# Transformer tower on one core: one-hot rows for three couples, the last couple written out, idle products in TensorE's waits

## The edit

Only three couples get one-hot rows; couple 3 has its position and type rows gathered. The one-hot rows are made couple by couple. phi is squared before the first embedding, and clearing the second half of the slots goes to ACT. TensorE's projection of a couple is split: the main products go first and wait for one eviction less, the quads come after the second attention product. In the loop the output projection stands ahead of the next couple's transposes, and DVE adds the attention before it takes the other statistics. The last couple and the end are written out, with banks 0 to 3 and the buffers of yn for the last couple's router rows, another order, and half of the slot copies of couples 6 and 7 on DVE. Products of the identity whose result nobody reads are put into TensorE's program in the fill and at the end.

```diff
+FIRST = 3
...
+        LAST = NC - 1
+        def router_rows(c):
+            return yn if c == LAST else xn
+        def router_rows_t(c):
+            return yn_t if c == LAST else xn_t
+        def router_bank(c):
+            return psum[:, 0 if c == LAST else MB, 0:3 * S]
+        def logit_bank(c):
+            return psum[:, 1, 0:S] if c == LAST else psum[:, MB, 3 * S:4 * S]
+        def dispatch_bank(c):
+            return psum[:, 3, 0:P] if c == LAST else psum[:, NBK, 3 * S:4 * S]
+        def slot_bank(c):
+            return psum[:, 2 if c == LAST else MB, 0:KT1 * P]
+        def slot_block(c, j, e):
+            part = slot_bank(c)[DB * j:DB * (j + 1)].rearrange("p (k j n e) -> p j e k n", k=KT1, j=J, e=2)
+            return slots_t[DB * e:DB * (e + 1), :, :, B * e + J * c + j], part[:, j, e]
...
+            def keep_busy(bank, cols, times=1):
+                for _ in range(times):
+                    mm(psum[:, bank, 0:cols], ident, ident.unsqueeze(1).to_broadcast([P, cols // P, P]), True, True)
...
+            def project_mains(c):
+                pe.wait_ge(xat_ready, c + 1)
+                if c > 0:
+                    pe.wait_ge(squared, 6 * c - 1)
...
             def project_quads(c):
-                pe.wait_ge(xat_ready, c + 1)
                 if c > 0:
                     pe.wait_ge(squared, 6 * c)
...
+            position_rows(0)
+            position_rows(1)
...
+            pe.wait_ge(emb_used, 1)
+            position_rows(2)
+            keep_busy(3, 4 * P, 3)
             turn_xa(0)
-            pe.wait_ge(pos_read, NB)
-            project_quads(0)
+            pe.wait_ge(pos_read, 2)
             project_mains(0)
             project_rests(0)
+            pe.wait_ge(pos_read, 3)
+            project_quads(0)
             project_pads(0)
             scores(0, 0)
...
+            for c in range(LAST):
+                scores(c, 1)
+                if c > 0:
+                    project_out(c - 1)
+                turn_xa(c + 1)
+                scores(c, 2)
+                weigh(c, 0)
+                if c > 1:
+                    turn_dispatch(c - 2)
+                project_mains(c + 1)
+                if c > 1:
+                    slots(c - 2)
+                project_rests(c + 1)
+                weigh(c, 1)
+                project_quads(c + 1)
+                project_pads(c + 1)
...
+            scores(LAST, 1)
+            project_out(LAST - 1)
+            scores(LAST, 2)
+            weigh(LAST, 0)
+            weigh(LAST, 1)
+            turn_y(LAST, 0)
+            turn_y(LAST, 1)
+            turn_dispatch(LAST - 2)
+            slots(LAST - 2)
+            turn_yn(LAST)
+            project_out(LAST)
+            turn_xn(LAST - 1)
+            logits(LAST - 1)
+            keep_busy(3, 4 * P)
+            turn_dispatch(LAST - 1)
+            slots(LAST - 1)
+            turn_xn(LAST)
+            keep_busy(3, 2 * P)
+            logits(LAST)
+            keep_busy(0, 4 * P, 2)
+            turn_dispatch(LAST)
+            slots(LAST)
+            keep_busy(0, 2 * P)
...
+            mask_scores(LAST, 2, 0)
+            mask_scores(LAST, 2, 1)
+            variances(None, None, LAST - 1)
+            dve.sem_inc(var_ready, 1)
+            normalise_y(LAST)
+            finish_norms(LAST, None, LAST - 1)
+            centre_router(LAST - 1)
+            variances(None, None, LAST)
+            dve.sem_inc(var_ready, 1)
+            dispatch_max(LAST - 1)
+            dispatch_norm(LAST - 1)
+            finish_norms(NC, None, LAST)
+            centre_router(LAST)
+            for c in (LAST - 1, LAST):
+                if c == LAST:
+                    dispatch_max(c)
+                    dispatch_norm(c)
+                dve.wait_ge(xs_full, c + 1)
+                for e in range(2):
+                    dve.tensor_copy(*slot_block(c, 1, e)).then_inc(slots_ready, 1)
```

More of the change, by code:

```diff
@@ L108, in tower_kernel @@
         assert end <= LATE, end
-        assert J * NB * S <= 2 * J * D + 3 * S
         at = EARLY_SLOT * SLOT + 3 * 8 * S
-        one_hot = [ring[:, at:at + J * NB * S], late[:, W1C + 2 * J * D:W1C + 2 * J * D + J * NB * S]]
-        assert J * NB * S <= 3 * 2 * S + 3 * S
+        one_hot = [ring[:, at:at + J * FIRST * S], late[:, W1C + 2 * J * D:W1C + 2 * J * D + J * FIRST * S]]
+        assert J * FIRST * S <= min(3 * 2 * S + 3 * S, J * D + 3 * S)
         probs = probs.rearrange("p (r g e m) -> p r g e m", r=3, g=4, e=2)
@@ L240, in landed @@
         def landed(k):
-            return 16 * J * (k // NB)
+            return 16 * J * ((k - FIRST) // NB + 1)
         def chain_columns(c):
@@ L384, in _ @@
                 gather_tok(k)
-            gather_tok(NB)
             pool.wait_ge(pt_stored, 16)
+            gather_pos_type(3)
+            gather_tok(4)
             pool.wait_ge(norm_loaded, 32)
@@ L406, in half, with turn_rows @@
                 return slice(DB * j, DB * (j + 1))
-            def turn_rows(rows, bank):
+            def keep_busy(bank, cols, times=1):
+                for _ in range(times):
+                    mm(psum[:, bank, 0:cols], ident, ident.unsqueeze(1).to_broadcast([P, cols // P, P]), True, True)
+            def turn_rows(rows, to):
                 flat = rows.rearrange("p j d -> p (j d)")
                 for k in range(3):
-                    ins = turn(pe, psum[:, bank, k * S:(k + 1) * S], flat[:, k * P:(k + 1) * P], P)
+                    ins = turn(pe, to[:, k * S:(k + 1) * S], flat[:, k * P:(k + 1) * P], P)
                 return ins
@@ L417, in turn_xa @@
                     pe.wait_ge(stashed, c - 2)
-                turn_rows(xa, MB).then_inc(xat_full, 1)
+                turn_rows(xa, psum[:, MB]).then_inc(xat_full, 1)
+            def project_mains(c):
+                pe.wait_ge(xat_ready, c + 1)
+                if c > 0:
+                    pe.wait_ge(squared, 6 * c - 1)
+                for j in range(J):
+                    for n in range(2):
+                        mm(psum[:, j, n * S:(n + 1) * S], w_a[:, j, n * D:n * D + P], xa_t[:, 2 * j, :], n == 0, False)
+                    mm(psum[:, j, 2 * S:2 * S + D], xa_t[:, 2 * j, :], w_a[:, j, 2 * D:3 * D], False, False)
             def project_quads(c):
-                pe.wait_ge(xat_ready, c + 1)
                 if c > 0:
@@ L432, in project_quads @@
                                w_a[:, j, n * D + P + 32 * i:n * D + P + 32 * (i + 1)], xa_t[:, 2 * j, :], n == 0, False)
[L434 to L438, removed]
             def project_rests(c):
@@ L469, in weigh @@
             def weigh(c, j):
-                if c == 0 and j == 0:
+                if c == 0 and j == 1:
                     pe.wait_ge(b1_ready, 1)
@@ L494, in turn_yn @@
                     pe.wait_ge(attended, c)
-                turn_rows(yn, NBK).then_inc(ynt_full, 1)
+                turn_rows(yn, psum[:, NBK]).then_inc(ynt_full, 1)
             def project_out(c):
@@ L507, in turn_xn @@
                 pe.wait_ge(xn_ready, c + 1)
-                if c > 0:
+                if 0 < c < LAST:
                     pe.wait_ge(slots_ready, 4 * c)
-                turn_rows(xn, MB).then_inc(xnt_full, 1)
+                turn_rows(router_rows(c), router_bank(c)).then_inc(xnt_full, 1)
             def logits(c):
@@ L515, in logits @@
                 pe.wait_ge(xnt_ready, c + 1)
+                rows_t = router_rows_t(c)
                 for j in range(J):
-                    mm(psum[:, MB, 3 * S:4 * S], phi_a[:, j, :], xn_t[:, 2 * j, :], j == 0, False)
-                mm(psum[:, MB, 3 * S:4 * S], phi_pad, xn_t[:, 1, :], False, True).then_inc(lt_full, 1)
+                    mm(logit_bank(c), phi_a[:, j, :], rows_t[:, 2 * j, :], j == 0, False)
+                mm(logit_bank(c), phi_pad, rows_t[:, 1, :], False, True).then_inc(lt_full, 1)
             def turn_dispatch(c):
@@ L522, in turn_dispatch @@
                 pe.wait_ge(attended, min(c + 2, NC))
-                turn(pe, psum[:, NBK, 3 * S:4 * S], disp, P).then_inc(dt_full, 1)
+                turn(pe, dispatch_bank(c), disp, P).then_inc(dt_full, 1)
             def slots(c):
@@ L528, in slots @@
                 for k in range(KT1):
-                    ins = mm(psum[:, MB, k * P:(k + 1) * P], xn[:, :, k:D:KT1], disp_t, True, True)
+                    ins = mm(slot_bank(c)[:, k * P:(k + 1) * P], router_rows(c)[:, :, k:D:KT1], disp_t, True, True)
                 ins.then_inc(xs_full, 1)
@@ L539, in _, with position_rows @@
             pe.wait_ge(rows_ready, 1)
[L540 to L546, removed]
+            for k in range(FIRST):
+                for j in range(J):
+                    b = J * k + j
+                    ins = mm(psum[:, XB + k, j * S:(j + 1) * S], ident[0:B, b:b + 1].to_broadcast([B, P]),
+                             id_rows[0:B, 0:S], j == 0, True)
+                ins.then_inc(rows_spread, 1)
+            def position_rows(k):
+                pe.wait_ge(one_hot_ready, 2 * (k + 1))
```

(180 more changed lines are left out.)

14 lines of the change are left out of this document (removed).

## The program it belongs to

```python
# x: 16 rows of 128 ids; D = 192; 12 heads of 16; 64 experts, hidden width 768; all float32
h  = layernorm(tok_table[x1] + pos_table[x1] + type_table[x0]) * gamma + beta   # x1 = mask input, x0 = x
n  = layernorm(h)
q, k = taylor_exp(n @ Wq), taylor_exp(n @ Wk)          # per head: 1, x/2, x(x)x/(4*sqrt2)
y  = causal_linear_attention(q, k, n @ Wv)             # sum(weights * v) / sum(weights)
h  = h + y @ Wo
xn = l2norm(layernorm(h))
lg = xn @ (scale * l2norm(phi))                        # 16 x 128 x 64
d, c = softmax over the 128 tokens, softmax over the 64 experts
xs = einsum('bmd,bmn->bnd', xn, d)                     # one slot of each expert per batch row
ys = gelu(xs @ w1 + b1) @ w2 + b2                      # every expert, weights streamed once
out = h + einsum('bnd,bmn->bmd', ys, c)
```

## The kernel as it stood

| | before |
|---|---|
| median of 3 runs | 318.94 us (318.79 to 320.09) |
| the profiled execution's own time | 319.5 us |
| its span in the trace | 317.8 us |
| PE busy | 256.3 us (81%) |
| DVE busy | 189.5 us (60%) |
| ACT busy | 101.2 us (32%) |
| weights and other DMA | 82.05 MB, mean 258 GB/s |

### One profiled run, no edit

One profiled execution on the slowest core, in us unless ns is written; L12 is line 12 of the kernel. 1 busy time (PEld: TensorE's weight loads), 2 busy tenths in 40 slices (PEclk: granted clock), 3 DMA queues, 4 the chain that ended last, 5 costly groups with the idle time before them and its releaser, 6 DMA issues.

```text
span 317.8 us, 5906 instructions
## 1 busy us (share of the span) xinstructions
PE 256.3 (81%) x2381; PEld 177.7 (56%) x2381; DVE 189.5 (60%) x505; ACT 101.2 (32%) x225; POOL 67.8 (21%) x70
## 2 busy tenths in 40 slices
PE   2956697899999889987487993998989692898886
PEld 2944474667767576755333543875656370286435
DVE  6789666686878668384203365767747280185435
ACT  0200446467585856672314235002020110110110
POOL 5730878688443211011000000000000000000000
PEclk9995779999999999999659999899999999699979
DMA  4963175837591000009807999999999999999926
GB/s 77 269 231 121 12 231 143 314 53 297 152 423 48 2 0 2 3 5 385 354 7 281 415 413 426 411 419 425 406 421 417 410 423 416 412 423 408 384 89 200
DMA packets 21852, 82.05 MB, mean 258 GB/s; under 512 B 2592, under 2 KB 8192, under 8 KB 17728
## 3 DMA queue, kind: packets, MB, share of 16 engines
q1 hardware_dynamic: 17360, 77.78, 61.9%
q0 software_dynamic: 1920, 2.36, 3.6%
q10 hardware_dynamic: 2544, 1.53, 1.8%
HBM read 79.89 MB, written 1.77 MB: 257 GB/s over the span
## 4 chain that ended last, share of the span: by engine, by line
PE 36%; DMA 33%; DVE 12%; ACT 8%; issue 6%; POOL 2%; SPq 1%; POOLq 0%; DVEq 0%; ACTq 0%
PE psum L403 33%; DMA ring<-in_L_ffn_w_dram 31%; PE psum L249 3%; ACT ring L1088 3%; ACT ring L1074 2%; DVE late L727 2%; POOL late L380 2%; DMA late<-in_L_tok_tok_table_dram,late 2%; DVE ring L722 1%; ACT late L1097 1%; DVE late L796 1%; ACT ring L1076 1%; DVE late L911 1%; ACT combine_t L1107 1%; DVE late L999 1%
## 5 line engine op out<-in xcount | busy, mean ns | idle before, releaser
L403 PE MATMUL psum<-late 128*128 128x192 f32 (+3 forms) x432 | 81.8, 340 | 8.2 <-DVE late L970 4.0
L403 PEld LDWEIGHTS psum<-late 128*128 128x128 f32 (+1 forms) x432 | 71.1, 203 | 15.8 <-issue 7.3
L403 PE MATMUL psum<-ring 128*32 128x128 f32 (+5 forms) x912 | 67.5, 334 | 12.2 <-ACT ring L1088 5.4
L403 PEld LDWEIGHTS psum<-ring 128*32 128x32 f32 (+3 forms) x912 | 46.2, 154 | 29.8 <-issue 19.8
L403 PE MATMUL psum<-ring,late 128*32 128x384 f32 (+2 forms) x432 | 45.4, 489 | 1.8 <-ACT late L1175 1.8
L403 PE MATMUL psum<-ring,slots_t 128*32 128x384 f32 x384 | 37.5, 544 | 9.3 <-DMA ring<-in_L_ffn_w_dram 7.9
L988 DVE TENSOR_TENSOR hidden<-hidden,psum 128x384 f32<-128x384 f32 x64 | 35.5, 554 | 9.5 <-PE psum L403 4.4
L722 DVE SCALAR_TENSOR_TENSOR ring<-ring,late 128x512 f32<-128x512 f32 x48 | 31.4, 695 | 11.3 <-ACT ring L1088 10.1
L403 PEld LDWEIGHTS psum<-ring,late 128*32 128x32 f32 (+1 forms) x432 | 21.5, 125 | 21.0 <-issue 21.0
L403 PEld LDWEIGHTS psum<-ring,slots_t 128*32 128x32 f32 x384 | 14.2, 121 | 30.6 <-issue 28.9
L249 PE MATMUL psum<-ident,late 128*128 128x128 f32 x112 | 19.1, 288 | 14.9 <-DVE late L999 5.4
(11 more groups left out here) (109 smaller groups left out, 221.6 us busy)
## 6 DMA issues: line engine op xcount, KB each, us to landing
ring<-in_L_ffn_w_dram SPq DMA_DIRECT2D x59, 1152.0 KB, 11.3
ring<-in_L_ffn_w_dram SPq DMA_DIRECT2D x8, 576.0 KB, 6.2
out_dram<-hidden SPq DMA_DIRECT2D x8, 192.0 KB, 2.1
late<-in_L_ffn_w_dram SPq DMA_DIRECT2D x1, 1152.0 KB, 13.4
late<-in_L_tok_tok_table_dram,late POOLq DMA_INDIRECT x16, 3.4
ring<-in_L_tok_type_table_dram SPq DMA_DIRECT2D x1, 192.0 KB, 3.6
ring<-in_L_attn_Wq_dram ACTq DMA_DIRECT2D x2, 96.0 KB
ring<-in_L_attn_Wk_dram ACTq DMA_DIRECT2D x2, 96.0 KB
```

The lines of the kernel that those rows point to most:

```text
L403: return pe.matmul(to, of, by, start=start, stop=stop, skip_group_check=True)
```

## A guess before measuring

The weights bound the kernel from about 168 us, once the first expert group has used its slots. Fill 4, loop 2 and end 5.5 us make 11.5, cut to 9.5: 309.5 us, between 305 and 314.5.

## On the chip

The kernel now needs 3.8% less time.

The changed kernel takes 307.07 us (median of 4 runs, 306.71 to 308.7) against 318.87 us before in the same comparison: a ratio of 0.9622, 95% interval 0.959 to 0.9654, 11.8 us less. The profiled execution took 307.01 us, its span is 305.3 us; the mean granted clock went from 0.93 to 0.955.

A forecast was written before the change was run, and what follows sets the result against it.

The forecast's parts named there:

- What brings the end of the first expert group forward comes off the end of the kernel: From about 168 us on the weights bound the kernel; their stream waits until the first expert group has used its slots.
- Fill: First projection, 6.61 us: 2.9 us less if idle products keep the clock up, about 1 us from position rows; sum 4 us.
- Loop: Couples' loop: main products wait for one square less, 0.3 us for each of seven couples, 2 us.
- the rest of the loop is TensorE's own work and stays: Couples' loop: apart from the waits for the last squares, nothing was expected to get shorter.
- End: From 154 us, last couple's logits, slots and first group: full clock, shared slot copies and earlier couple 6 work, sum 5.5 us.
- The slot copies shared by two engines: Couples' end: sharing the slot copies gives about 0.6 us.
- The new order: Couples' end: taking couple 6's softmax and slots from ahead of the last output projection gives about 1.5 us.
- The cut from 11.5 to 9.5 us: Whole sum: the clock will hardly stay full in every wait, so 9.5 us are counted on instead of 11.5.
- Slower: Fill: idle products don't lift the clock and cost up to 6.7 us ahead of the first transposes; about 321 us, chance 0.03.

## Review

### Why the prediction was right, and where it was not

The forecast was 309.5 us, from a sum of 11.5 us cut to 9.5; measured were 11.8 us less, 307.07 us. The main cause is TensorE's clock, kept up by idle products (products whose result nobody reads): without them, all else as changed, the kernel took 314.3 us, 7.2 us more, and idle products alone, put into the kernel before, took it from 320.25 to 313.2 us in the same comparison. All else of the change, without idle products, is worth 4.7 us (319.0 to 314.3 us).

**What brings the end of the first expert group forward comes off the end of the kernel.** Right. From the end of the group's first products (those with w1) to the end of the span it takes 149.9 us before, 149.7 us after, and 148.7 to 149.6 us in the six kernels of the experiments, while that end moved between 155.6 and 168.0 us. In the changed kernel two shifts of the clock behind that point, 1.3 us lost and 1.7 us won, nearly cancel (last section).

**Fill, 2.9 us by clock and 1 us by fewer position rows.** Right. The first projection fell from 6.6 to 4.0 us at a clock of 0.92 instead of 0.56. From the first transposes to the first q and k evictions (couple 0) it took 9.16 us before, 5.27 us after and 7.59 us without idle products. Those products thus give 2.3 us. Of the 1.6 us that came without them, 0.9 us are an earlier start of the projection, whose main products wait for the position rows of two couples instead of four. The other 0.7 us are a shorter projection, 5.9 instead of 6.6 us at a clock of 0.67 instead of 0.56 between 27 and 34 us, so clock once more. In the window from 20 to 27 us, without idle products and with TensorE busy 3.77 of 7.00 us, the clock was 0.50 (the level of 1.2 GHz); with them, busy 6.21 us, it was 0.81. That TensorE's clock follows what the engine did before is what the Trainium skill says too, in "TensorE: Matmul & The Clock Gate", Part 1, in these words: "the default state is throttled, and activity releases the throttle." These two windows agree with it. The busy time of one window alone does not tell its clock: between 34 and 41 us the changed kernel was granted 0.59 with TensorE busy 6.63 of 7.00 us.

**Loop, 0.3 us for each of seven couples, since the main products wait for one square less.** The sum, 2 us, was near (2.8 us measured) and the mechanism right: with the quads alone (the projection's products of 32 columns) put back ahead of the main products, the wait for the last squares came back (2.5 us in five couples) and 2.65 us of the gain went, 1.8 us of it in the last four couples. It was not spread evenly. In the first three couples the period hardly changed (13.66, 12.73, 14.75 us before, 13.78, 12.42, 14.77 us after), in the last four it fell from 14.04 to between 13.1 and 13.9 us. The step that failed is that the rest of the loop is TensorE's own work and stays: TensorE now waits 4.6 us in four couples for VectorE's router rows, where it waited 1.5 us in two before.

**End, 5.5 us.** The size was right (3.0 us up to the first group and 2.4 us in it), two terms of it were not. Clock gave about 1.5 us between couple 7's q and k evictions and the group (28.45 us without idle products, 26.90 us with them) and 1.9 us in the group (6.0 to 4.1 us). The slot copies shared by two engines, put at 0.6 us, gave 1.3 us, since in the new order both couples' copies are on the path: with all of them back on ScalarE the stretch took 28.17 us. The new order, put at 1.5 us, gave only what is left, 0.1 to 0.2 us by subtraction, if the shares add up; it was not run alone. The traces show where it went. The last router rows are ready 19.45 us after couple 7's q and k evictions begin instead of 21.01, which is the 1.5 us. But couple 6's slots now stand between these rows and the logits: their transposes wait on TensorE for couple 6's slot products, and the eviction on ScalarE for its copies, so that rows ready at 143.99 us have their logits only from 145.89 us, 1.9 us later (1.5 us before, with transposes at the low clock).

**The cut from 11.5 to 9.5 us for a clock that won't stay full.** This step failed. At the couples' end, from 132 to 156 us, the clock was 1.00 throughout. It did fall elsewhere. In couple 0 it was 0.59, but couple 0 was as slow before, at 0.69. In the first group's second products (those with w2) the fall cost 1.3 us of the lead, which the last group won back (last section).

**Slower, by idle products in the way, 321 us.** This did not come, but its mechanism is real. How long the fill's three idle products take goes with the clock: in four kernels with the same fill it was from 3.0 us, at 0.91, to 4.1 us, at 0.66. In the changed kernel they end 0.1 us before the transposes begin. In the one where they took 4.1 us, the kernel with all slot copies on ScalarE, VectorE had the rows ready at 24.94 us and the transposes began at 25.80. Four of them, put into the kernel before and partly at the low clock, held the transposes up by 1.5 us.

### What to carry to other kernels

Read the granted clock of each stretch beside its products: where short work on TensorE alternates with waits for other engines on the chain to the end, products nobody reads, sized to the wait and put where they can't delay ready work, may be worth more than a better order (here 7.2 us against 4.7 for all the rest). When work is put earlier in a program, look at what now stands between the last operand and its use on each engine's queue; here that gave back nearly all that the earlier operand had won. A wait taken away from the busiest engine is worth its full length only until the next engine's chain is as long; here TensorE came to wait for VectorE.

### What the runs showed that was not expected

The clock fell although no wait was long: in the changed kernel without idle products, at the couples' end, no wait of TensorE is over 1.83 us, and yet the clock was 0.50 from 152 to 160 us.

Where it falls is not told by the last wait alone. After a wait of 0.99 us the first group's first products took 5.65 us in the kernel before with idle products, and 4.08 us in the changed kernel with all slot copies on ScalarE; with longer idle products in place of that wait, the former took 4.08 us too. In the changed kernel the first group's second products took 5.75 us instead of 4.08 and the last group's 4.08; in the kernel before it was the other way round, 4.08 and 5.77 us, with the same waits ahead of them to within 0.01 us (0.81 and 0.47 us). The first group's, after and then before:

```profile
159.14 5.75 PE L430 MATMUL psum<-ring,late 128*32 128x384 f32 x48 [0.81 <-ACT late L1264]
```

```profile
171.50 4.08 PE L403 MATMUL psum<-ring,late 128*32 128x384 f32 x48 [0.81 <-ACT late L1175]
```

The fall in the first group costs weights: their next transfers are issued 9.4 us after the first ones instead of 7.7 us (as without idle products). So the lead over the kernel before is 12.4 us at the end of the group's first products, 11.1 us when the last chained weights have landed (270.37 and 259.30 us), and 12.5 us at the end of the span, where the last group gives 1.7 us back. The order of work in the last couple and in the group alone does not decide it: the changed kernel with the quads put back has the same program from the last couple on and the same waits to within 0.03 us, and its second products took 4.08 us in the first group and 5.71 us in the last. Why the clock falls in the one and not in the other stays open.

The granted clock misses the low level at the start. In the kernel before it is given as 1.00 from 10 to 20 us, and yet the position rows' products of 192 columns start 0.64 us apart up to 16.07 us and 0.32 us apart from 16.43 us on. The lengths of equal products tell the clock there, and the span's mean of 0.93 does not hold this stretch.
